# Attention over 32 images: inverse row sums spread by DMA over a DRAM buffer in place of TensorE transposes

## Chip, cores and metric

One core of a Trainium2 chip (trn2). The metric is the device time of one execution in microseconds (us), the median of several runs. The inputs are 32 images of 128 channels and 1024 tokens, float32.

## The reference, cut to what matters

```python
def _L0_conv_ref(x, gamma, beta, W_kqv, b_kqv, W_proj, b_proj):
    B, C, H, W = x.shape                       # 32, 128, 32, 32
    scale = jnp.sqrt(C)
    mean = jnp.mean(x, axis=(0, 2, 3), keepdims=True)
    var = jnp.var(x, axis=(0, 2, 3), keepdims=True)
    t = (x - mean) * jax.lax.rsqrt(var + EPS)
    t = t * gamma[None, :, None, None] + beta[None, :, None, None]
    t = t.reshape(B, C, H * W).transpose(0, 2, 1)
    kqv = t @ W_kqv.T + b_kqv
    q, k, v = jnp.split(kqv, 3, axis=-1)
    s = jnp.einsum('bnc,bmc->bnm', q, k) / scale
    attn = jax.nn.softmax(s, axis=-1)
    o = jnp.einsum('bnm,bmc->bnc', attn, v)
    o = o @ W_proj.T + b_proj
    return o.transpose(0, 2, 1).reshape(B, C, H, W) + x
```

## The kernel before

After a pass that takes the batch statistics, the kernel goes through 256 tiles of 128 queries, eight to an image; four tiles are a group, whose value sums fill one PSUM bank of 128 channels x 512 queries. For each tile TensorE makes the scores in three products of high and low parts, VectorE takes the row maximum, ScalarE the exponential with its row sum, and VectorE transposes the result in blocks of 32 (`turned`). SyncE's queue then moves the blocks to their partitions, 16 transfers per group; ScalarE and GpSimd split what lands into high and low parts, and TensorE forms the value sums, a quarter of a group in each step, 12 to 15 steps behind the group's first scores. The softmax division is put off to the value sums: the inverse row sums lie one to a partition, and four transposes against the identity lay them along the free axis on all partitions (`inv_bank`), from where ScalarE copies them to SBUF. VectorE multiplies the value sums by them into `scaled` and, one step later, adds bias and input into `x_in`, from which the result is stored. All engines run fixed programs in this order, with waits on semaphores between them.

Of the kernel before, what the change touches and what calls it, by code (L numbers as in the profile page):

```python
# [4 lines left out]
F32 = mybir.dt.float32  # L41
F32R = mybir.dt.float32r
ACT = mybir.ActivationFunctionType
ALU = mybir.AluOpType
# [16 lines left out]
PV_LAG = SLAB_LAG + GROUP + 1  # L61
ROWS_LAG = PV_LAG + 1
OUT_LAG = PV_LAG + GROUP
# [29 lines left out]

def attention_program(nc, x, gamma, beta, w_kqv, b_kqv, w_proj, b_proj, out):
    x_v = x.rearrange("b c h w -> c b (h w)")
# [5 lines left out]
    with ExitStack() as ctx:  # L101
# [39 lines left out]
        inv_sum = sb("inv_sum", [P, INVERSES])  # L141
        inv_rows = sb("inv_rows", [P, BANK])
        scaled = sb("scaled", [P, BANK])

# [4 lines left out]
        projected = [psum(f"projected{k}", [P, BANK]) for k in range(2)]  # L149
        value_sums = psum("value_sums", [P, BANK])  # L150
        inv_bank = psum("inv_bank", [P, GROUP, P])

# [29 lines left out]
        pt_low_ready = sem("pt_low_ready")  # L182
        inv_turned = sem("inv_turned")
        inv_copied = sem("inv_copied")
        highs_used = sem("highs_used")
        value_sums_ready = sem("value_sums_ready")
        value_read = sem("value_read")
        out_ready = sem("out_ready")
# [18 lines left out]
        def _(sp):  # L207
# [29 lines left out]

            def moves(group, buf, reload=None):
                for a in range(BLOCKS):
                    move(group, buf, a)  # L240
                    if a == 1 and reload:
                        reload()

            def reload(pair, parity):
# [18 lines left out]
            for g in range(PAIR_GROUPS - 1):  # L263
                moves(g, g % 2)

            with sp.Fori(1, PAIRS - 1) as pair:
                first = (pair - 1) * PAIR_GROUPS + (PAIR_GROUPS - 1)
                for parity in range(2):
                    moves(first + parity * GROUPS, 1)
                    store(pair - 1, parity)  # L270
                    moves(first + (parity * GROUPS + 1), 0, lambda: reload(pair - 1, parity))
            for parity in range(2):
                last = (PAIRS - 1) * PAIR_GROUPS - 1 + parity * GROUPS
                moves(last, 1)
                store(PAIRS - 2, parity)
                moves(last + 1, 0)
            moves(PAIRS * PAIR_GROUPS - 1, 1)
            for parity in range(2):
# [52 lines left out]
        def _(act):  # L331
# [7 lines left out]
            act.wait_ge(setup_matmul, 2)  # L339
            nc.scalar.copy(a_raw[:, :], value_sums[:, 0:CHANNELS]).then_inc(setup_done, 1)  # L340
            nc.scalar.mul(a_scaled[:, :], value_sums[:, 0:CHANNELS], float(CHANNELS) ** -0.5).then_inc(setup_done, 1)

# [59 lines left out]

            def copy_inverses(group):
                act.wait_ge(inv_turned, group + 1)

                after(act, value_read, group)

                nc.scalar.copy(by_tile(inv_rows[:, :]), inv_bank[:, :, :].rearrange("p t (a i) -> p t a i", a=BLOCKS),
                               ).then_inc(inv_copied, 1)

            def exponentials(tile, j):
# [7 lines left out]
            def step(pair, j, last=False):  # L419
                batch, parity, r = pair * 2, j // TILES, j % TILES  # L420
                for a in range(BLOCKS):
                    event = lagged(pair, j, SLAB_LAG + a)
                    if event:
                        slab_high_part(event[0] * PAIR_GROUPS + event[1], event[1] % 2, a)
                event = lagged(pair, j, ROWS_LAG)
                if event:
                    copy_inverses(event[0] * PAIR_GROUPS + event[1])
                if j >= PAIR:
                    return
                if r in V_HIGH_STEPS:  # L430
                    proj_high_part(batch + parity, BANKS + V_HIGH_STEPS.index(r), parity)
                if not (last and parity):
                    if r == HIGH_STEP:
                        u_high_part(batch + (parity + 1), 1 - parity)
                    if r in Y_HIGH_STEPS:
                        proj_high_part(batch + (parity + 1), Y_HIGH_STEPS.index(r), 1 - parity)
                exponentials(pair * PAIR + j, j)
                if r in CENTRE_STEPS and not (last and parity):
                    centre(*((pair, 1) if parity == 0 else (pair + 1, 0)), CENTRE_STEPS.index(r))
# [13 lines left out]
        def _(dve):  # L453
# [52 lines left out]
            def turn_blocks(tile, group, j):  # L506

                buf, t = j // GROUP % 2, j % GROUP
                if t == 0:

                    for a in range(BLOCKS):
                        after(dve, moved[a], (group - 1) * MOVE_COUNT)
                dve.wait_ge(exp_ready, tile + 1)
                nc.vector.transpose(turned[:, buf, :, :, t, :].rearrange("p q m i -> p m q i"),  # L514
                                    probs[:, j % PROBS, :].rearrange("p (m q j) -> p m q j", m=TILES, q=BLOCKS),
                                    ).then_inc(turned_ready, 1)
                nc.vector.reciprocal(inv_sum[:, j % INVERSES:j % INVERSES + 1],
                                     row_sum[:, j % SMALL:j % SMALL + 1]).then_inc(inv_ready, 1)

            def scale_values(group):  # L520
                dve.wait_ge(value_sums_ready, group + 1)
                dve.wait_ge(inv_copied, group + 1)

                after(dve, out_ready, group)
                nc.vector.tensor_tensor(scaled[:, :], value_sums[:, :], inv_rows[:, :], ALU.mult).then_inc(value_read, 1)  # L525

            def output(group, pair, parity, half):

                dve.wait_ge(value_read, group + 1)
                o = x_in[:, bass.ds(x_slot(pair, parity) + half * BANK, BANK)]  # L530
                nc.vector.scalar_tensor_tensor(out=o, in0=scaled[:, :], scalar=out_bias[:, :], in1=o,  # L531
                                               op0=ALU.add, op1=ALU.add).then_inc(out_ready, 1)

            def step(pair, j, first=False, last=False):
                batch, parity, r = pair * 2, j // TILES, j % TILES
                if j < PAIR:
                    row_max(pair * PAIR + j, j)
                event = lagged(pair, j, OUT_LAG - 1)
                if event:
                    scale_values(event[0] * PAIR_GROUPS + event[1])  # L540
                event = lagged(pair, j, OUT_LAG)
                if event:
                    output(event[0] * PAIR_GROUPS + event[1], event[0], event[1] // GROUPS, event[1] % GROUPS)

# [32 lines left out]
        def _(pe):  # L577
# [4 lines left out]
            nc.tensor.transpose(projected[0][:, 0:CHANNELS], wp_in[:, :], ident[:, :]).then_inc(setup_matmul, 1)  # L582
            nc.tensor.matmul(value_sums[:, 0:CHANNELS], wq, wk, start=True, stop=True).then_inc(setup_matmul, 1)

# [47 lines left out]

            def spread_inverses(group, g):

                pe.wait_ge(inv_ready, (group + 1) * GROUP)

                after(pe, inv_copied, group)
                for t in range(GROUP):
                    slot = (g * GROUP + t) % INVERSES
                    done = nc.tensor.transpose(inv_bank[:, t, :], inv_sum[:, slot:slot + 1].to_broadcast([P, P]), ident[:, :])  # L640
                done.then_inc(inv_turned, 1)


            VALUE_PASSES = ((v_high, pt_high), (v_low, pt_high), (v_high, pt_low))
# [4 lines left out]
            def value_quarter(group, batch, g, q):  # L649

                buf, vbuf = g % 2, g // GROUPS
                for n in range(q * QUARTER, (q + 1) * QUARTER):
                    v, pt, t = VALUE_PRODUCTS[n]
                    if n == 0:

                        pe.wait_ge(pt_high_ready, (group + 1) * BLOCKS)
                        pe.wait_ge(proj_low, batch * CHUNKS + CHUNKS)
                        after(pe, value_read, group)
                    if n == LOW_FROM:

                        pe.wait_ge(pt_low_ready, (group + 1) * BLOCKS)
                    done = nc.tensor.matmul(value_sums[:, :], v[:, vbuf, t * CHANNELS:(t + 1) * CHANNELS], pt[:, buf, :, t, :],  # L662
                                            start=(n == 0), stop=(n == len(VALUE_PRODUCTS) - 1))
# [5 lines left out]
            def step(pair, j, last=False):  # L669
# [3 lines left out]
                for q in range(GROUP):  # L673
                    event = lagged(pair, j, PV_LAG + q)
                    if event:
                        group = event[0] * PAIR_GROUPS + event[1]
                        if q == 0:
                            spread_inverses(group, event[1])
                        value_quarter(group, event[0] * 2 + event[1] // GROUPS, event[1], q)
# [32 lines left out]
```

## Time and profile before

| | before |
|---|---|
| time, median of 3 runs | 945.84 us (945.82 to 945.89) |
| span of the profiled execution | 943.8 us |
| PE (TensorE matmul) busy | 858.2 us, 91% |
| DVE (VectorE) busy | 874.0 us, 93% |
| ACT (ScalarE) busy | 721.6 us, 76% |
| POOL (GpSimd) busy | 702.2 us, 74% |
| queue of SyncE, share of the 16 DMA engines | 75.8% |
| chain that ended last | PE 32%, DVE 22%, issue 17%, SPq 11%, POOL 8%, DMA 6% |

A row of the profile gives the line of the kernel, the engine, the operation with its output and inputs and their shapes, how often it ran, then its busy time and the mean of one in ns, then the idle time of the engine just before these instructions and which engine's work ended most of it. PEld is TensorE's weight load, SPq the queue of SyncE. Matmuls overlap in the records, so their means are longer than the time by which one follows another.

### The profile page before, as it was taken

Reading aid. Unit: us, or ns where it says so; the run is one execution under the profiler, and the core shown is the slowest. Engines: PE = TensorE matmul, PEld = TensorE weight load, DVE = VectorE, ACT = ScalarE, POOL = GpSimd, SP = SyncE. Lnnn points to the kernel's source line nnn. Section 1 sums busy time; section 2 is a strip of 40 time slices with the busy share of each in tenths; the row PEclk is TensorE's granted clock in tenths of the full one; section 3 lists DMA queues with packets and bytes.
Section 4 is the critical chain, followed back from the end, with each engine's and each line's share of the span. In section 5 each row is a group of like instructions: output and inputs, shape, how many; then the busy total and the mean of one; then the engine's idle time right before and its main releaser. Section 6 shows DMA issues by size and latency. Waiting matters only on the chain.

```text
span 943.8 us, 15046 instructions
## 1 busy us (share of the span) xinstructions
PE 858.2 (91%) x4045; PEld 700.7 (74%) x4045; DVE 874.0 (93%) x1100; ACT 721.6 (76%) x1069; POOL 702.2 (74%) x325
## 2 busy tenths in 40 slices
PE   1067999999999999999999999999999999998996
PEld 1045888887888788888878788888887888887874
DVE  7979999999999999999999999999999999998983
ACT  1058887888888888888888888888888888887772
POOL 0015788878777888887778888877788888776875
PEclk9999999999999999999999999999999999999998
DMA  9917677887777778877777788777777887777684
GB/s 340 410 62 179 152 194 193 218 203 184 192 184 191 193 194 215 207 186 189 187 187 194 194 212 210 187 188 190 185 192 194 209 213 190 185 192 177 151 198 121
DMA packets 64255, 185.05 MB, mean 196 GB/s; under 512 B 18673, under 2 KB 19185, under 8 KB 64241
## 3 DMA queue, kind: packets, MB, share of 16 engines
q1 hardware_dynamic: 62976, 184.62, 75.8%
q10 hardware_dynamic: 1264, 0.27, 0.1%
q8 instruction: 6, 0.10, 0.0%
q14 instruction: 9, 0.07, 0.0%
HBM read 33.82 MB, written 16.78 MB: 54 GB/s over the span
## 4 chain that ended last, share of the span: by engine, by line
PE 32%; DVE 22%; issue 17%; SPq 11%; POOL 8%; DMA 6%; ACT 3%; DVEq 1%; ACTq 0%; POOLq 0%
PE value_sums L662 13%; SPq L234 10%; DVE turned L514 8%; DVE neg_max L503 7%; DMA pt_raw<-turned 5%; PE scores L628 5%; POOL pt_low L306 5%; PE scores L629 4%; PE scores L630 4%; POOL u_low L296 3%; DVE x_in L531 3%; PE projected L613 3%; DVE stats L461 2%; ACT pt_high L401 1%; DMA turned<-in_x 1%
## 5 line engine op out<-in xcount | busy, mean ns | idle before, releaser
L306 POOL TENSOR_TENSOR pt_low<-pt_raw,pt_high 128x1024 fp32r<-128x1024 f32 x256 | 613.4, 2409 | 167.3 <-ACT pt_high L401 139.8
L416 ACT ACTIVATE probs<-scores,neg_max 128x1024 f32<-128x1024 f32 x256 | 286.4, 1119 | 155.0 <-DVE neg_max L503 153.4
L503 DVE TENSOR_REDUCE neg_max<-scores 128x1 f32<-128x1024 f32 x256 | 309.7, 1210 | 34.4 <-PE scores L630 34.2
L514 DVE STREAM_TRANSPOSE turned<-probs 128x1024 f32<-128x1024 f32 x256 | 315.2, 1231 | 1.2 <-DMA pt_raw<-turned 1.2
L401 ACT CAST pt_high<-pt_raw 128x1024 fp32r<-128x1024 f32 x256 | 266.7, 1042 | 6.6 <-DMA pt_raw<-turned 6.6
L628 PE MATMUL scores<-u_high,y_high 128*128 128x512 f32 x512 | 211.2, 413 | 21.1 <-ACT probs L416 18.6
L629 PE MATMUL scores<-u_low,y_high 128*128 128x512 f32 x512 | 201.1, 393 | 0.0
L630 PE MATMUL scores<-u_high,y_low 128*128 128x512 f32 x512 | 200.5, 392 | 0.0
L662 PE MATMUL value_sums<-pt_high,v_high 128*128 128x512 f32 x512 | 146.5, 409 | 6.0 <-issue 2.8
L628 PEld LDWEIGHTS scores<-u_high,y_high 128*128 128x128 f32 x512 | 96.7, 189 | 56.5 <-ACT probs L416 36.3
L662 PE MATMUL value_sums<-pt_high,v_low 128*128 128x512 f32 x512 | 137.4, 391 | 0.0
L662 PE MATMUL value_sums<-pt_low,v_high 128*128 128x512 f32 x512 | 136.6, 389 | 0.1
L296 POOL TENSOR_TENSOR u_low<-u,u_high 128x512 fp32r<-128x512 f32 x62 | 93.3, 1505 | 48.6 <-ACT u_high L379 48.6
L630 PEld LDWEIGHTS scores<-u_high,y_low 128*128 128x128 f32 x512 | 96.4, 188 | 21.7
L662 PEld LDWEIGHTS value_sums<-pt_high,v_low 128*128 128x128 f32 x512 | 97.0, 189 | 20.7
L662 PEld LDWEIGHTS value_sums<-pt_low,v_high 128*128 128x128 f32 x512 | 96.0, 188 | 20.8 <-POOL pt_low L306 0.5
L662 PEld LDWEIGHTS value_sums<-pt_high,v_high 128*128 128x128 f32 x512 | 92.9, 192 | 24.0 <-issue 3.9
L629 PEld LDWEIGHTS scores<-u_low,y_high 128*128 128x128 f32 x512 | 96.8, 189 | 17.1
L531 DVE SCALAR_TENSOR_TENSOR x_in<-scaled,out_bias,x_in 128x512 f32 (+1 forms) x64 | 108.4, 1693 | 0.1
L613 PEld LDWEIGHTS projected<-v_weight,u 128*128 128x128 f32 x512 | 66.9, 191 | 5.1
L613 PE MATMUL projected<-v_weight,u 128*128 128x128 f32 x512 | 67.3, 274 | 0.0
L525 DVE TENSOR_TENSOR scaled<-value_sums,inv_rows 128x512 f32<-128x512 f32 x64 | 43.8, 685 | 19.5 <-PE value_sums L662 9.4
(64 smaller groups left out, 619.1 us busy)
## 6 DMA issues: line engine op xcount, KB each, us to landing
pt_raw<-turned SPq DMA_DIRECT2D x1024, 128.0 KB, 2.5
turned<-in_x SPq DMA_DIRECT2D x32, 512.0 KB, 8.8
x_in<-in_x SPq DMA_DIRECT2D x32, 512.0 KB, 4.7
out_dram<-x_in SPq DMA_DIRECT2D x32, 512.0 KB, 2.9
w_in<-in_w_kqv ACTq DMA_DIRECT2D x1, 192.0 KB, 4.3
wp_in<-in_w_proj ACTq DMA_DIRECT2D x1, 64.0 KB, 5.3
col_in<-in_b_kqv ACTq DMA_DIRECT2D x2, 0.5 KB, 10.7
col_in<-in_gamma ACTq DMA_DIRECT2D x1, 0.5 KB, 7.6
```

Source lines behind the costliest of these rows:

```text
L296: nc.gpsimd.tensor_tensor(u_low[:, buf, s], u[:, buf, s], u_high[:, buf, s].bitcast(F32), ALU.subtract).then_inc(u_low_ready, 1)
L306: nc.gpsimd.tensor_tensor(slab(pt_low[:, buf, a]), pt_raw[:, a, :], slab(pt_high[:, buf, a]).bitcast(F32), ALU.subtract).then_inc(pt_low_r ...
L401: nc.scalar.copy(pt_high[:, buf, a].rearrange("p m i -> p (m i)"), pt_raw[:, a, :]).then_inc(pt_high_ready, 1)
L416: nc.scalar.activation(probs[:, j % PROBS, :], scores[j % 2][:, :], ACT.Exp, bias=neg_max[:, s:s + 1], scale=1.0, accum_out=row_sum[:, s:s ...
L503: nc.vector.tensor_reduce(neg_max[:, j % SMALL:j % SMALL + 1], scores[j % 2][:, :], axis=AX.X, op=ALU.max, negate=True).then_inc(max_ready, 1)
L514: nc.vector.transpose(turned[:, buf, :, :, t, :].rearrange("p q m i -> p m q i"), probs[:, j % PROBS, :].rearrange("p (m q j) -> p m q j", ...
L531: nc.vector.scalar_tensor_tensor(out=o, in0=scaled[:, :], scalar=out_bias[:, :], in1=o, op0=ALU.add, op1=ALU.add).then_inc(out_ready, 1)
L613: done = nc.tensor.matmul(bank[:, t * CHANNELS:(t + 1) * CHANNELS], u[:, buf, token:token + P], v_weight[:, :], start=True, stop=True)
L628: nc.tensor.matmul(o, y_high[:, buf, rows], u_high[:, buf, s], start=True, stop=False)
L629: nc.tensor.matmul(o, y_high[:, buf, rows], u_low[:, buf, s], start=False, stop=False)
L630: done = nc.tensor.matmul(o, y_low[:, buf, rows], u_high[:, buf, s], start=False, stop=True)
L662: done = nc.tensor.matmul(value_sums[:, :], v[:, vbuf, t * CHANNELS:(t + 1) * CHANNELS], pt[:, buf, :, t, :], start=(n == 0), stop=(n == l ...
```

## The change

The four transposes on TensorE, their PSUM bank and ScalarE's copy go. VectorE takes one reciprocal of four columns per group instead of one per tile. SyncE stores the four columns (128 x 4) to a DRAM buffer after the group's moves, and, in the middle of the next group's moves, reads the 512 values back onto all 128 partitions. The value sums alternate between two PSUM banks; VectorE scales them in place there, and the add, now in the same step as the scaling, reads them from PSUM.

```diff
-        inv_rows = sb("inv_rows", [P, BANK])
-        scaled = sb("scaled", [P, BANK])
+        inv_rows = sb("inv_rows", [P, 2, BANK])
 
         stat_in = turned.rearrange("p b q m t i -> p (b q m t i)").rearrange("p (k n) -> p k n", k=STAT_SLOTS)
 
 
         scores = [psum(f"scores{k}", [P, TOKENS]) for k in range(2)]
         projected = [psum(f"projected{k}", [P, BANK]) for k in range(2)]
-        value_sums = psum("value_sums", [P, BANK])
-        inv_bank = psum("inv_bank", [P, GROUP, P])
+        value_sums = [psum(f"value_sums{k}", [P, BANK]) for k in range(2)]
...
+            def store_inverses(group, g):
+
+                sp.wait_ge(inv_ready, group + 1)
+                sp.sem_inc(sp_waits)
+                slot = g % (INVERSES // GROUP) * GROUP
+                sp.dma_start(inverses[g % 2], inv_sum[:, slot:slot + GROUP]).then_inc(inv_stored[g % 2], 16)
+
+            def spread_inverses(group, g):
+
+                sp.wait_ge(inv_stored[g % 2], (group - g % 2) * 8 + 16)
+                sp.sem_inc(sp_waits)
+
+                after(sp, scaled_ready, group - 1)
+                sp.sem_inc(sp_waits)
+                row = inverses[g % 2].rearrange("p t -> (p t)").partition_broadcast(P)
+                sp.dma_start(inv_rows[:, g % 2, :], row).then_inc(inv_spread[g % 2], 16)
+
+            def moves(group, g, reload=None, first=False):
                 for a in range(BLOCKS):
-                    move(group, buf, a)
+                    move(group, g % 2, a)
+                    if a == 1 and not first:
+                        spread_inverses(group - 1, (g - 1) % PAIR_GROUPS)
                     if a == 1 and reload:
                         reload()
+                store_inverses(group, g)
...
-            def copy_inverses(group):
-                act.wait_ge(inv_turned, group + 1)
-
-                after(act, value_read, group)
-
-                nc.scalar.copy(by_tile(inv_rows[:, :]), inv_bank[:, :, :].rearrange("p t (a i) -> p t a i", a=BLOCKS),
-                               ).then_inc(inv_copied, 1)
...
-                nc.vector.reciprocal(inv_sum[:, j % INVERSES:j % INVERSES + 1],
-                                     row_sum[:, j % SMALL:j % SMALL + 1]).then_inc(inv_ready, 1)
-
-            def scale_values(group):
+                if t == GROUP - 1:
+                    first = j - t
+                    nc.vector.reciprocal(inv_sum[:, first % INVERSES:first % INVERSES + GROUP],
+                                         row_sum[:, first % SMALL:first % SMALL + GROUP]).then_inc(inv_ready, 1)
+
+            def scale_values(group, g):
                 dve.wait_ge(value_sums_ready, group + 1)
-                dve.wait_ge(inv_copied, group + 1)
-
-                after(dve, out_ready, group)
-                nc.vector.tensor_tensor(scaled[:, :], value_sums[:, :], inv_rows[:, :], ALU.mult).then_inc(value_read, 1)
+                dve.wait_ge(inv_spread[g % 2], (group - g % 2) * 8 + 16)
+
+                sums = value_sums[g % 2].rearrange("p (a t i) -> p a t i", a=BLOCKS, t=GROUP)
+                nc.vector.tensor_tensor(sums, sums, inv_rows[:, g % 2, :].rearrange("p (a i t) -> p a t i", a=BLOCKS, t=GROUP),
+                                        ALU.mult).then_inc(scaled_ready, 1)
 
             def output(group, pair, parity, half):
-
-                dve.wait_ge(value_read, group + 1)
+                group_bank = half % 2
+
+                dve.wait_ge(scaled_ready, group + 1)
                 o = x_in[:, bass.ds(x_slot(pair, parity) + half * BANK, BANK)]
-                nc.vector.scalar_tensor_tensor(out=o, in0=scaled[:, :], scalar=out_bias[:, :], in1=o,
+                nc.vector.scalar_tensor_tensor(out=o, in0=value_sums[group_bank][:, :], scalar=out_bias[:, :], in1=o,
...
-                event = lagged(pair, j, OUT_LAG - 1)
-                if event:
-                    scale_values(event[0] * PAIR_GROUPS + event[1])
                 event = lagged(pair, j, OUT_LAG)
                 if event:
+                    scale_values(event[0] * PAIR_GROUPS + event[1], event[1])
...
-            def spread_inverses(group, g):
-
-                pe.wait_ge(inv_ready, (group + 1) * GROUP)
-
-                after(pe, inv_copied, group)
-                for t in range(GROUP):
-                    slot = (g * GROUP + t) % INVERSES
-                    done = nc.tensor.transpose(inv_bank[:, t, :], inv_sum[:, slot:slot + 1].to_broadcast([P, P]), ident[:, :])
-                done.then_inc(inv_turned, 1)
...
-                        after(pe, value_read, group)
+                        after(pe, out_ready, group - 1)
                     if n == LOW_FROM:
 
                         pe.wait_ge(pt_low_ready, (group + 1) * BLOCKS)
-                    done = nc.tensor.matmul(value_sums[:, :], v[:, vbuf, t * CHANNELS:(t + 1) * CHANNELS], pt[:, buf, :, t, :],
+                    done = nc.tensor.matmul(value_sums[g % 2][:, :], v[:, vbuf, t * CHANNELS:(t + 1) * CHANNELS], pt[:, buf, :, t, :],
...
+    inverses = nc.dram_tensor("inverses", (2, P, GROUP), F32, kind="Internal").ap()
```

## Rows read from the trace of the kernel before

**Rows 1.** Groups by line, 300 to 700 us (x, busy us, mean ns, idle us before).

```profile
L503 DVE TENSOR_REDUCE neg_max<-scores 128x1 f32<-128x1024 f32 x119 | 143.9, 1209 | 14.6 <-PE scores L630 14.6
L628 PE MATMUL scores<-u_high,y_high 128*128 128x512 f32 x238 | 97.7, 410 | 7.7 <-ACT probs L416 7.7
L531 DVE SCALAR_TENSOR_TENSOR x_in<-scaled,out_bias,x_in 128x512 f32 x30 | 50.0, 1666 | 0.0
L493 DVE SCALAR_TENSOR_TENSOR y_low<-projected,y_bias,y_high 128x512 fp32r<-128x512 f32 x30 | 21.8, 727 | 0.0
L525 DVE TENSOR_TENSOR scaled<-value_sums,inv_rows 128x512 f32<-128x512 f32 x30 | 20.5, 684 | 2.0
```

**Rows 2.** Chain that ended last, 440 to 560 us (start us, us, what).

```profile
440.47 0.44 PE inv_bank L640 x4
```

**Rows 3.** Page, DMA queues (packets, MB, share) and issues (KB each, us to landing).

```profile
q1 hardware_dynamic: 62976, 184.62, 75.8%
...
pt_raw<-turned SPq DMA_DIRECT2D x1024, 128.0 KB, 2.5
```

More of the change, by code:

```diff
@@ L61 @@
 PV_LAG = SLAB_LAG + GROUP + 1
-ROWS_LAG = PV_LAG + 1
 OUT_LAG = PV_LAG + GROUP
@@ L91, in lagged, with attention_program @@
     return (pair, g) if g >= 0 else (pair - 1, g + PAIR_GROUPS)
-def attention_program(nc, x, gamma, beta, w_kqv, b_kqv, w_proj, b_proj, out):
+def attention_program(nc, x, gamma, beta, w_kqv, b_kqv, w_proj, b_proj, inverses, out):
     x_v = x.rearrange("b c h w -> c b (h w)")
@@ L182, in attention_program @@
         pt_low_ready = sem("pt_low_ready")
-        inv_turned = sem("inv_turned")
-        inv_copied = sem("inv_copied")
+        inv_stored = [sem(f"inv_stored{k}") for k in range(2)]
+        inv_spread = [sem(f"inv_spread{k}") for k in range(2)]
         highs_used = sem("highs_used")
         value_sums_ready = sem("value_sums_ready")
-        value_read = sem("value_read")
+        scaled_ready = sem("scaled_ready")
         out_ready = sem("out_ready")
@@ L236, in move @@
                                  ).then_inc(moved[a], 16)
-            def moves(group, buf, reload=None):
+            def store_inverses(group, g):
[11 more added lines that the diff above has]
+            def moves(group, g, reload=None, first=False):
                 for a in range(BLOCKS):
-                    move(group, buf, a)
+                    move(group, g % 2, a)
+                    if a == 1 and not first:
+                        spread_inverses(group - 1, (g - 1) % PAIR_GROUPS)
                     if a == 1 and reload:
                         reload()
+                store_inverses(group, g)
             def reload(pair, parity):
@@ L263, in _ @@
             for g in range(PAIR_GROUPS - 1):
-                moves(g, g % 2)
+                moves(g, g, first=(g == 0))
             with sp.Fori(1, PAIRS - 1) as pair:
@@ L268, in _ @@
                 for parity in range(2):
-                    moves(first + parity * GROUPS, 1)
+                    moves(first + parity * GROUPS, (parity * GROUPS - 1) % PAIR_GROUPS)
                     store(pair - 1, parity)
-                    moves(first + (parity * GROUPS + 1), 0, lambda: reload(pair - 1, parity))
+                    moves(first + (parity * GROUPS + 1), parity * GROUPS, lambda: reload(pair - 1, parity))
             for parity in range(2):
                 last = (PAIRS - 1) * PAIR_GROUPS - 1 + parity * GROUPS
-                moves(last, 1)
+                moves(last, (parity * GROUPS - 1) % PAIR_GROUPS)
                 store(PAIRS - 2, parity)
-                moves(last + 1, 0)
-            moves(PAIRS * PAIR_GROUPS - 1, 1)
+                moves(last + 1, parity * GROUPS)
+            moves(PAIRS * PAIR_GROUPS - 1, PAIR_GROUPS - 1)
+            spread_inverses(PAIRS * PAIR_GROUPS - 1, PAIR_GROUPS - 1)
             for parity in range(2):
@@ L339, in _ @@
             act.wait_ge(setup_matmul, 2)
-            nc.scalar.copy(a_raw[:, :], value_sums[:, 0:CHANNELS]).then_inc(setup_done, 1)
-            nc.scalar.mul(a_scaled[:, :], value_sums[:, 0:CHANNELS], float(CHANNELS) ** -0.5).then_inc(setup_done, 1)
+            nc.scalar.copy(a_raw[:, :], value_sums[0][:, 0:CHANNELS]).then_inc(setup_done, 1)
+            nc.scalar.mul(a_scaled[:, :], value_sums[0][:, 0:CHANNELS], float(CHANNELS) ** -0.5).then_inc(setup_done, 1)
             act.wait_ge(setup_done, 3)
@@ L424, in step @@
                         slab_high_part(event[0] * PAIR_GROUPS + event[1], event[1] % 2, a)
-                event = lagged(pair, j, ROWS_LAG)
-                if event:
-                    copy_inverses(event[0] * PAIR_GROUPS + event[1])
                 if j >= PAIR:
@@ L537, in step @@
                     row_max(pair * PAIR + j, j)
-                event = lagged(pair, j, OUT_LAG - 1)
-                if event:
-                    scale_values(event[0] * PAIR_GROUPS + event[1])
                 event = lagged(pair, j, OUT_LAG)
                 if event:
+                    scale_values(event[0] * PAIR_GROUPS + event[1], event[1])
                     output(event[0] * PAIR_GROUPS + event[1], event[0], event[1] // GROUPS, event[1] % GROUPS)
@@ L582, in _ @@
             nc.tensor.transpose(projected[0][:, 0:CHANNELS], wp_in[:, :], ident[:, :]).then_inc(setup_matmul, 1)
-            nc.tensor.matmul(value_sums[:, 0:CHANNELS], wq, wk, start=True, stop=True).then_inc(setup_matmul, 1)
+            nc.tensor.matmul(value_sums[0][:, 0:CHANNELS], wq, wk, start=True, stop=True).then_inc(setup_matmul, 1)
             pe.wait_ge(setup_done, 1)
@@ L676, in step @@
                         group = event[0] * PAIR_GROUPS + event[1]
-                        if q == 0:
-                            spread_inverses(group, event[1])
                         value_quarter(group, event[0] * 2 + event[1] // GROUPS, event[1], q)
@@ L707 @@
     dram = [nc.dram_tensor(name, a.shape, F32, kind="ExternalInput").ap() for name, a in arrays.items()]
+    inverses = nc.dram_tensor("inverses", (2, P, GROUP), F32, kind="Internal").ap()
     out = nc.dram_tensor("out_dram", arrays["in_x"].shape, F32, kind="ExternalOutput").ap()
-    attention_program(nc, *dram, out)
+    attention_program(nc, *dram, inverses, out)
     ran = run_bass_kernel_spmd(nc, [arrays], core_ids=[0])
```

## The prediction

> Where the change acts, two engines bound the loop together. In the 400 us from 300 to 700, VectorE waits 14.6 us ahead of its row maxima and TensorE 7.7 us ahead of its first score product [rows 1]; both are otherwise full, and the chain of waits passes from one to the other.
>
> The change takes four transposes per group off TensorE. They hold the queue for 0.44 us [rows 2], so 64 groups give 28 us. ScalarE loses one copy per group, which is not on the path. On VectorE the add takes 1666 ns with both large operands in SBUF; the same operation with its first operand in PSUM takes 727 ns (y_low), and the add will now read PSUM [rows 1]. That frees 64 x 0.94 = 60 us, less if writing the scaled sums to PSUM makes the 684 ns multiply longer. Three of four reciprocals go as well. VectorE therefore frees more than TensorE, and TensorE's 28 us should be what arrives. Two banks also let the first value product start without the previous scaling, worth a few us more.
>
> Against it stand two more transfers per group on the queue of SyncE. The broadcasts write 256 KB each, 16.8 MB in all; at the queue's own rate, 184.62 MB in 75.8% of the span, that is 65 us of the sixteen engines, 7% of the span, beside 64 stores of tiny rows [rows 3]. A transfer lands in 2.5 us [rows 3] and has about two groups of time, so the rows aren't waited for; but the moves behind a broadcast land later, and I put 3 us on that. The sum: 945.8 - 28 - 3 + 3 = 918 us.
>
> The strongest way to slower is that queue: if the moves behind each broadcast come so late that every group loses 0.6 us more than it gains, the time is about 955 us.
>
> I predict 918 us, with a range of 902 to 940 us; faster by over 0.2% with chance 0.87, within 0.2% 0.04, slower 0.09.

## The result and the profile after

The changed kernel takes 931.29 us (930.29 to 933.06) beside 945.87 us before, a ratio of 0.9848 (0.9833 to 0.9862): 14.6 us faster. The prediction's 918 us lies 13 us below; its gain of 28 us is about twice the measured one.

The page after, in its rows on the queue, on the chain that ended last and on the issues of transfers:

```profile
span 929.7 us, 14500 instructions
...
q1 hardware_dynamic: 81408, 201.54, 83.2%
...
issue 20%; DVE 16%; DMA 16%; SPq 15%; PE 14%; POOL 12%; ACT 6%; DVEq 1%; ACTq 0%; POOLq 0%
...
pt_raw<-turned SPq DMA_DIRECT2D x1024, 128.0 KB, 2.8
...
x_in<-in_x SPq DMA_DIRECT2D x32, 512.0 KB, 6.2
inv_rows<-inverses SPq DMA_DIRECT2D x64, 256.0 KB, 3.9
out_dram<-x_in SPq DMA_DIRECT2D x32, 512.0 KB, 3.6
inverses<-inv_sum SPq DMA_DIRECT2D x64, 2.0 KB, 3.5
```

TensorE held 32% of the chain before and holds 14% now; DMA and SyncE's queue went from 17% to 31%. The queue carries 16.9 MB more. A move lands in 2.8 us at the median, where it took 2.5 [rows 3], and a load of the next input in 6.2 us, where it took 4.7.

The groups by line after, 300 to 700 us (x, busy us, mean ns, idle us before and what ended it), answering to [rows 1]:

```profile
L485 DVE STREAM_TRANSPOSE turned<-probs 128x1024 f32<-128x1024 f32 x120 | 147.9, 1233 | 20.1 <-DMA pt_raw<-turned 20.1
L383 ACT CAST pt_high<-pt_raw 128x1024 fp32r<-128x1024 f32 x121 | 126.1, 1042 | 12.8 <-DMA pt_raw<-turned 12.7
L474 DVE TENSOR_REDUCE neg_max<-scores 128x1 f32<-128x1024 f32 x121 | 145.8, 1205 | 7.5 <-PE scores L603 7.5
L601 PE MATMUL scores<-u_high,y_high 128*128 128x512 f32 x240 | 98.3, 410 | 6.9 <-ACT probs L390 5.4 <-DVE y_low L464 1.2
L498 DVE TENSOR_TENSOR value_sums<-value_sums,inv_rows 128x512 f32<-128x512 f32 x30 | 32.6, 1085 | 0.0
L355 ACT ACTIVATE u<-x_in,bn 128x512 f32 x30 | 24.3, 811 | 11.0 <-DMA x_in<-in_x 11.0
L506 DVE SCALAR_TENSOR_TENSOR x_in<-value_sums,out_bias,x_in 128x512 f32 x30 | 22.5, 752 | 5.0 <-DVE value_sums L498 2.9
```

The transpose in the kernel before, in the same stretch:

```profile
L514 DVE STREAM_TRANSPOSE turned<-probs 128x1024 f32<-128x1024 f32 x119 | 146.5, 1231 | 0.0
```

The add fell from 1666 to 752 ns; the prediction had 727 ns from the y_low row. Two things were not predicted. The multiply rose from 684 to 1085 ns. And the transpose, which had no idle time ahead of it before, now waits 20.1 us for moves, while ScalarE waits 12.7 us for moves ahead of its casts and 11.0 us for the input of the next image.

What the wait looks like in the timeline after (start us, us, what), first VectorE and then SyncE's queue:

```profile
505.43 0.14 DVE L490 RECIPROCAL inv_sum<-row_sum 128x4 f32<-128x4 f32 x1
505.48 1.19 DVE L474 TENSOR_REDUCE neg_max<-scores 128x1 f32<-128x1024 f32 x1
508.57 1.25 DVE L485 STREAM_TRANSPOSE turned<-probs 128x1024 f32<-128x1024 f32 x1 [1.90 <-DMA pt_raw<-turned]
```

```profile
497.26 0.43 SPq L214 DMA_DIRECT2D inv_rows<-inverses  x1
498.14 0.36 SPq L175 DMA_DIRECT2D x_in<-in_x  x1
498.62 5.36 SPq L195 DMA_DIRECT2D pt_raw<-turned  x8
504.09 0.56 SPq L204 DMA_DIRECT2D inverses<-inv_sum  x1
505.67 4.96 SPq L195 DMA_DIRECT2D pt_raw<-turned  x8
```

The time from issue to landing (us), first of the eight moves issued from 498.62, then of the eight issued from 505.67, then, in the kernel before, of the eight issued from 476.70 behind an input's load alone:

```profile
DMA to landing us min/median/max: 4.3/5.1/5.9
```

```profile
DMA to landing us min/median/max: 2.4/2.5/2.8
```

```profile
DMA to landing us min/median/max: 3.4/3.9/5.2
```

`turned` has two buffers, so the first transpose of a group needs the moves of the group but one before. The eight moves behind the broadcast and the input's load are issued from 498.62 to 503.98. The last of them is issued at 503.33 and lands 5.0 us later, at about 508.3. The transpose that reuses their buffer could have started at 508.57 - 1.90 = 506.67 and starts at 508.57, just behind that landing.

There are 16 such waits from 300 to 700 us, and 15 of them come once per image, 26 to 27 us apart, where both the broadcast and the load of the next input stand ahead of the moves. Over the 400 us the moves behind both landed in 5.0 us at the median and those behind a broadcast alone in 3.0; in the kernel before, those behind a load alone landed in 3.5 us. So the late moves are those behind the broadcast and the load together.

### The profile page after: what moved, and what is told of

It is laid out like the page before. It is cut to its first block, busy times and chain, and to the rows that moved or that the text cites. A ratio compares the mean times of both kernels' runs of the same rounds, so it can differ in the third digit from the quotient of the medians.

```text
span 929.7 us, 14500 instructions
## 1 busy us (share of the span) xinstructions
PE 835.9 (90%) x3789; PEld 673.7 (72%) x3789; DVE 830.8 (89%) x908; ACT 697.9 (75%) x1005; POOL 689.6 (74%) x325
## 4 chain that ended last, share of the span: by engine, by line
issue 20%; DVE 16%; DMA 16%; SPq 15%; PE 14%; POOL 12%; ACT 6%; DVEq 1%; ACTq 0%; POOLq 0%
DMA pt_raw<-turned 13%; SPq L195 13%; POOL pt_low L288 10%; PE value_sums L624 5%; DVE neg_max L474 5%; DVE turned L485 5%; DVE value_sums L498 3%; POOL u_low L278 2%; ACT probs L390 2%; ACT pt_high L383 2%; PE scores L601 2%; PE scores L603 2%; PE scores L602 2%; DVE stats L432 2%; ACT u L355 2%
## 5 line engine op out<-in xcount | busy, mean ns | idle before, releaser
L474 DVE TENSOR_REDUCE neg_max<-scores 128x1 f32<-128x1024 f32 x256 | 308.6, 1205 | 17.1 <-PE scores L603 16.9
L624 PE MATMUL value_sums<-pt_high,v_high 128*128 128x512 f32 x512 | 139.2, 395 | 7.9 <-ACT pt_high L383 7.9
L624 PEld LDWEIGHTS value_sums<-pt_high,v_high 128*128 128x128 f32 x512 | 97.3, 190 | 29.5 <-ACT pt_high L383 8.8
L278 POOL TENSOR_TENSOR u_low<-u,u_high 128x512 fp32r<-128x512 f32 x62 | 80.0, 1291 | 48.7 <-ACT u_high L361 48.7
L498 DVE TENSOR_TENSOR value_sums<-value_sums,inv_rows 128x512 f32<-128x512 f32 x64 | 69.4, 1084 | 20.8 <-PE value_sums L624 20.8
L579 PE MATMUL projected<-u_high,a_high 128*128 128x512 f32 x64 | 29.0, 453 | 47.9 <-DVE u_low L536 34.8
```

The lines of the kernel that those rows point to most:

```text
L278: nc.gpsimd.tensor_tensor(u_low[:, buf, s], u[:, buf, s], u_high[:, buf, s].bitcast(F32), ALU.subtract).then_inc(u_low_ready, 1)
L474: nc.vector.tensor_reduce(neg_max[:, j % SMALL:j % SMALL + 1], scores[j % 2][:, :], axis=AX.X, op=ALU.max, negate=True).then_inc(max_ready, 1)
L624: done = nc.tensor.matmul(value_sums[g % 2][:, :], v[:, vbuf, t * CHANNELS:(t + 1) * CHANNELS], pt[:, buf, :, t, :], start=(n == 0), stop= ...
```

## The experiments

### Both transfers taken away

```diff
 def store_inverses(group, g):
+    if not (isinstance(group, int) and group < 2):
+        return
 def spread_inverses(group, g):
+    if not (isinstance(group, int) and group < 2):
+        return
-    dve.wait_ge(inv_spread[g % 2], (group - g % 2) * 8 + 16)
+    dve.wait_ge(inv_spread[g % 2], 16)
```

> The changed kernel (931.3 us), with its store and its broadcast of the inverse row sums only for the first two groups; all later groups are scaled by those rows, so the softmax division of the other 62 groups is left out, and no other instruction. Theory Q (the two transfers hold back the moves on SyncE's queue, and the first transpose of every second group waits for a move): about 917 us, the time that the prediction's sum gives without them; VectorE's wait for moves ahead of its transposes (20.1 us of the 400 us from 300 to 700) goes to near 0. Theory M (the multiply in place takes 1085 ns instead of 684 and VectorE sets the pace): 929 to 932 us.

Measured: 907.93 us (907.82 to 908.82), ratio to the kernel before 0.9597 (0.9581 to 0.9614). The transfers cost 931.3 - 907.9 = 23.4 us, where theory Q's 917 us would have made them 14 us, and the rest of the change gains 38 us. The stretch from 300 to 700 us (PE, PEld, DVE, ACT, POOL busy, clock, DMA share, GB/s) of the kernel before, the changed kernel and this one:

```profile
300.00:700.00 400.00, 392.38 (x1875) 322.83 (x1876) 383.38 (x477) 332.43 (x494) 327.72 (x149) 1.00 0.79 196
```

```profile
300.00:700.00 400.00, 386.48 (x1770) 312.44 (x1770) 367.42 (x391) 324.20 (x466) 323.92 (x150) 1.00 0.86 217
```

```profile
300.00:700.00 400.00, 397.79 (x1826) 322.85 (x1825) 380.25 (x404) 329.83 (x481) 335.21 (x156) 1.00 0.82 204
```

Without transfers TensorE is busy for 397.8 of 400 us and sets the time alone; with them it is down to 386.5, at the same granted clock of 1.00. VectorE's wait for moves is gone:

```profile
L489 DVE STREAM_TRANSPOSE turned<-probs 128x1024 f32<-128x1024 f32 x124 | 152.5, 1230 | 0.0
L605 PE MATMUL scores<-u_high,y_high 128*128 128x512 f32 x248 | 101.3, 408 | 0.3
```

### The broadcast to 16 partitions only

```diff
     row = inverses[g % 2].rearrange("p t -> (p t)").partition_broadcast(P)
-    sp.dma_start(inv_rows[:, g % 2, :], row).then_inc(inv_spread[g % 2], 16)
+    rows = P if isinstance(group, int) and group < 2 else 16
+    row = inverses[g % 2].rearrange("p t -> (p t)").partition_broadcast(rows)
+    sp.dma_start(inv_rows[0:rows, g % 2, :], row).then_inc(inv_spread[g % 2], 16)
```

> The changed kernel with the broadcast reaching only 16 of the 128 partitions from the third group on (32 KB instead of 256 KB); both transfers stay in their places on the queue with their waits. The rows of the other 112 partitions stay those of the first two groups, so their division is left out. Theory Q with the bytes as the cost: close to the kernel without transfers, 917 to 921 us. Theory Q with the places on the queue and the waits ahead of them as the cost: 927 to 931 us. Theory M: 929 to 932 us.

Measured: 911.7 us (909.39 to 913.19), ratio 0.9643 (0.9621 to 0.9664). The places on the queue, their waits and the tiny store cost 911.7 - 907.9 = 3.8 us; the other 19.6 us belong to the other 112 partitions of the broadcast, their bytes and packets. VectorE's wait for moves is 1.2 us where it was 20.1. The time lies under both of theory Q's ranges, which were reckoned from 917 us without transfers; of the two, the size of the broadcast is the one that costs.

### The inverse rows read as they lie

```diff
-    inv_rows[:, g % 2, :].rearrange("p (a i t) -> p a t i", a=BLOCKS, t=GROUP)
+    inv_rows[:, g % 2, :].rearrange("p (a t i) -> p a t i", a=BLOCKS, t=GROUP)
```

> The changed kernel with the multiply reading the inverse rows as they lie, and not with a step of four elements; the factors then belong to other queries, nothing else changes. If the step is what makes the multiply long, it falls from 1085 ns to about 690 ns, and theory M expects 931 less up to 64 x 0.4 = 26 us, 905 to 920 us. Theory Q expects 929 to 932 us whatever the multiply takes, since VectorE then waits longer for the moves. If the multiply stays at 1085 ns, writing to PSUM in place is what makes it long, and the time is 931 us by both.

Measured: 923.01 us (921.9 to 923.85), ratio 0.9756 (0.9737 to 0.9775). The groups by line of this kernel, 300 to 700 us:

```profile
L485 DVE STREAM_TRANSPOSE turned<-probs 128x1024 f32<-128x1024 f32 x123 | 151.5, 1232 | 24.7 <-DMA pt_raw<-turned 24.7
L498 DVE TENSOR_TENSOR value_sums<-value_sums,inv_rows 128x512 f32<-128x512 f32 x31 | 21.3, 688 | 0.0
```

The step of four elements makes the multiply long, since it takes 688 ns without it while it still writes to PSUM in place. The time falls by 8.3 us, less than the 25 us that 64 x 0.397 us makes, while the wait for moves grows from 20.1 to 24.7 us. Theory Q expected no change and is wrong in that; theory M expected 905 to 920 us and misses as well. Both limits act: the multiply's step is worth 8.3 us here, the transfers 23.4 us in the run without them.

### The two transfers added to the kernel before

```diff
+    unused_rows = sb("unused_rows", [P, 2, BANK])
 for a in range(BLOCKS):
     move(group, g % 2, a)
+    if a == 1 and not first:
+        spread_inverses(group - 1, (g - 1) % PAIR_GROUPS)   # to unused_rows
     ...
+store_inverses(group, g)
 ...
+dve.wait_ge(inv_spread[g % 2], (group - g % 2) * 8 + 16)   # ahead of the multiply
```

> The kernel before (945.9 us) with the two transfers per group added in the places that they have in the changed kernel, to a tile that nobody reads; the transposes, the copy, the multiply and the add stay as they were. Its queue waited 61 us of the 400 us from 300 to 700 for the transposes of VectorE, the two transfers take about 1 us of issue per group, 30 us in that stretch. Theory Q: the moves land later here too, 948 to 960 us. Theory M: the transfers cost nothing, 945 to 947 us.

Measured: 954.23 us (951.81 to 958.38), ratio 1.0079 (1.0048 to 1.0109), 8 us slower, as theory Q expected (interval 5 to 10 us). The profiled execution is the slowest of the four, 958.4 us. From 300 to 700 us its transposes wait for moves here too, and its add, which was 1666 ns, has become longer:

```profile
L538 DVE STREAM_TRANSPOSE turned<-probs 128x1024 f32<-128x1024 f32 x118 | 145.4, 1232 | 8.5 <-DMA pt_raw<-turned 7.0 <-ACT probs L440 1.4
L556 DVE SCALAR_TENSOR_TENSOR x_in<-scaled,out_bias,x_in 128x512 f32 x29 | 54.5, 1878 | 0.0
```

The same transfers cost 8 us where the engines set a longer period, and 23 us where they want a shorter one. How much of the 8 us comes by the longer add and how much by the waits isn't separated.

### The transposes and the copy taken from the kernel before

```diff
 def spread_inverses(group, g):
+    if not (isinstance(group, int) and group == 0):
+        return
 def copy_inverses(group):
+    if not (isinstance(group, int) and group == 0):
+        return
-    dve.wait_ge(inv_copied, group + 1)
+    dve.wait_ge(inv_copied, 1)
```

> The kernel before (945.9 us) with the four transposes on TensorE and the copy on ScalarE for the first group only; all later groups are scaled by the first group's rows, so their own division is left out. The add still reads SBUF and takes its 1666 ns. The changed kernel without its transfers took 907.9 us, 38 us under the kernel before, where the prediction had 31 us with 28 of them from the transposes. Theory T (TensorE's 28 us arrive by themselves): about 918 us. Theory V (VectorE holds part of it back until its add gets short, so the gain is the two together): 928 to 940 us, with VectorE full and TensorE waiting for the exponentials.

Measured: 929.34 us (927.83 to 929.82), ratio 0.9812 (0.9796 to 0.9829). The transposes and the copy alone give 17 us, not 28: theory V. Its waits from 300 to 700 us (us in total, times, longest us) and the add:

```profile
PE scores L630 <- ACT probs L418: 14.8, 15, 1.0
```

```profile
L533 DVE SCALAR_TENSOR_TENSOR x_in<-scaled,out_bias,x_in 128x512 f32 x30 | 50.0, 1667 | 0.0
```

TensorE waits 14.8 us for the exponentials, twice the 7.7 us of [rows 1], and VectorE is busy for 389 of 400 us. What is left of the 38 us, 21, comes from the rest of the change together: the short add, the single reciprocal and the second bank, less the longer multiply. No run takes these apart.

### The broadcast on ScalarE's queue

```diff
 # SyncE: spread_inverses removed from moves(); in store_inverses:
+    after(sp, inv_spread[g % 2], (group - g % 2) * 8)
 # ScalarE, in step(), behind the slabs' high parts:
+    event = lagged(pair, j, PV_LAG)
+    if event:
+        spread_inverses(event[0] * PAIR_GROUPS + event[1], event[1])
```

> The changed kernel (931.3 us) with the broadcast issued from ScalarE's queue in the step in which the value sums of the group begin, about one group before the rows are needed; the store stays on SyncE's queue and waits for the broadcast of two groups before. The computation is the same. Theory Q, order (the broadcast costs because moves stand behind it in one queue): 908 to 916 us. Theory Q, engines (its 256 KB take time of the sixteen DMA engines that the moves need, whatever queue holds them): 925 to 935 us, and the share of the DMA engines in use stays near 86% between 300 and 700 us.

Measured: 914.32 us (913.21 to 914.76), ratio 0.9655 (0.9639 to 0.9671), in the range of theory Q, order. The computation and the bytes are those of the changed kernel, and 17 of the 23.4 us are back. The DMA queues between 300 and 700 us (packets, MB, share) and the transpose's wait in that stretch:

```profile
q1 hardware_dynamic: 32622, 81.19, 79.9%
q10 hardware_dynamic: 4320, 7.87, 7.8%
```

```profile
L486 DVE STREAM_TRANSPOSE turned<-probs 128x1024 f32<-128x1024 f32 x124 | 152.7, 1232 | 6.7 <-DMA pt_raw<-turned 6.7
```

The engines are in use for 88% of the time, more than the 86% of the changed kernel, so their load as such isn't what cost the 17 us. What did is that the broadcast went out ahead of the moves and of the input's load, in their own queue and at that moment. This run changed the queue and also the moment of issue (a later step of the group), and doesn't tell these two apart. ScalarE's wait for the next input is gone as well (11.0 us in the changed kernel), so the 17 us aren't those of the transposes' wait alone; its casts still wait 14.3 us for moves. No run moved the input's load away from the broadcast instead.

## Why the prediction was right in direction and too large in size

The kernel got faster, 945.9 to 931.3 us, because the engines were relieved of more than the new transfers cost. The main cause of the measured 14.6 us is a difference of two terms: the relief of the engines, 38.0 us, and the two transfers per group, 23.4 us. Both are measured by one run, the changed kernel with its store and broadcast left out after the second group, at 907.9 us. The prediction's sum was 31 us less 3 us. It was 20 us short on the transfers and 7 us short on the relief, so the two misses partly cancel; that the time lies within its range of 902 to 940 us is owed in part to this.

**The price of the transfers was the step that failed.** The prediction said that the inverse rows have time enough, which is right, and that the moves behind a broadcast would land somewhat later, for 3 us in all. No working stood behind the 3 us. The price measured 23.4 us. The rows were in time although the broadcast took 4.2 us to land, not 2.5. The moves go through two buffers of transposed tiles, and the first transpose of a group waits until the moves of the group but one before have landed. In the kernel before there was no such wait from 300 to 700 us; in the changed kernel it was 20.1 us, and ScalarE waited 11.0 us for the next input besides. All but one of the 16 waits came once per image, where a broadcast (256 KB) and the load of the next input (512 KB) both stood ahead of the moves: these moves landed in 5.0 us at the median, those behind a broadcast alone in 3.0, and in the kernel before those behind a load alone in 3.5. With the broadcast cut to 16 partitions, in the same place, the kernel took 911.7 us: the places on the queue cost 4 us and the size of the broadcast 20 us. With the whole broadcast on ScalarE's queue, issued in the step in which the group's value sums begin, it took 914.3 us, although the DMA engines were in use for 88% of the stretch instead of 86%. So the cost is mostly that of standing ahead of transfers that other engines wait for, the moves and the input's load, in their queue and at that moment. Which of the two, the queue or the moment, wasn't separated, and no run moved the input's load instead.

The Trainium skill, "DMA: Bandwidth & Descriptors", section "Queues, rings and completion order", says that each DMA engine takes packets in turn from the queues that have work for it. By that, moves in SyncE's queue need not wait for the whole of a broadcast that lies in ScalarE's; the 17 us agree with it, and no run here shows the turns themselves.

The prediction's slower case had a slip in its sum: a loss of 0.6 us per group more than the gain would be 64 x 0.6 = 38 us above 945.8, 984 us. Its 955 us comes out when the 0.6 us are added to the 918 us. The measured loss is 23.4 / 64 = 0.37 us per group.

**The price depends on the period in which it is taken.** The same two transfers added to the kernel before made it 8 us slower (954.2 us), already more than the 3 us. Part of that may have come by the add, which took 1878 ns there instead of 1666. The reading that fits the runs, and that none of them tests by itself, is this. In the kernel before the period of the loop was longer, and SyncE's queue, which waited 61.2 us for transposes in 400 us, had room. Once the engines want to run 4% faster, 16 moves at about 0.6 us of issue, the buffers that they wait for and the landing times stay as they are, and the same transfers cost three times as much. In the changed kernel the queue waited 16.2 us for transposes, and 40.4 us with the transfers left out.

**The relief was sized too low.** The prediction counted 28 us for four transposes per group, which should arrive whole since VectorE frees more, and 3 us for the value products that no longer wait for the previous scaling. The relief measured 38.0 us. TensorE had been busy for 392.4 of 400 us and was busy for 397.8 with the transfers left out. Scaled to the whole run, an estimate, its idle time fell from 18 to 5 us: 13 us in place of the 3, and the other 25 us are near the 28 for the transposes. VectorE's share in this was needed: with the transposes and the copy alone taken from the kernel before it took 929.3 us, only 17 us less, as VectorE, full at 389 of 400 us with its add still at 1667 ns, held the rest back, and TensorE's wait for exponentials grew from 7.7 to 14.8 us. The short add, the single reciprocal and the second bank together, less the longer multiply, gave 21 us more.

**The add was right, by the right rows.** It was predicted to fall from 1666 ns to the 727 ns of the same operation with its first operand in PSUM, and took 752 ns. Before, single adds took between 752 and 2972 ns; after, between 750 and 755. One of 2.51 us, from 509.62 to 512.13, lay beside two subtractions of GpSimd that ended at 511.58. Where an add started first, at 495.73, it took 0.77 us, and the subtraction that GpSimd started at 495.91 took 1.74 us; after the change no subtraction of that kind took more than 1.32 us. The Trainium skill, "SBUF — State Buffer", section "SBUF: two separate sides", says that a VectorE operation with two SBUF inputs and a GpSimd operation that reads SBUF exclude each other for a whole instruction. The spread of the durations before and its absence after agree with that, on both engines.

**The multiply was missed.** The prediction allowed for more than 684 ns if writing to PSUM took longer. It took 1085 ns, for another reason: it reads the inverse rows with a step of four float32, since the DMA stores them in the order of the 128 partitions. With the rows read in order and the result still written to PSUM it took 688 ns, and the kernel 923.0 us, 8.3 us less. The Trainium skill, "SBUF — State Buffer", section "Door 1: The DMA port swizzle", tells of SBUF lines of 16 bytes that want at least two accesses each for full bandwidth; a step of four float32 touches each line once, and 1085 against 688 ns agrees. The same note counts a stride of four float32 as free; here it was not.

## What to carry to other kernels

Before work is moved from a full engine to a queue, find who waits for the transfers behind the new ones, look for large transfers that already stand there, and price them in the period that the relieved kernel will have: the same two transfers cost 8 us in the old period and 23 us in the new. A large transfer that is needed late goes to a queue, and a moment, in which nothing urgent stands behind it; that alone, queue and moment together, took this kernel from 931.3 to 914.3 us. Where two engines are both full, relieve both, and look at the innermost step of an operand that a DMA has laid down in a new order.

## What the runs showed of the hardware

- A multiply of 128 x 512 float32 with one operand read from SBUF in steps of 16 bytes took 1085 ns, and 688 ns with that operand read in order; reading and writing PSUM in place cost nothing visible (684 ns from PSUM to SBUF before).
- A broadcast of a DRAM row of 2 KB to 128 partitions landed 4.2 us after its issue at the median of the stretch, on SyncE's queue and on ScalarE's alike; cut to 16 partitions it took 2.0 us.
- The reciprocal of four columns took 135 ns where that of one took 118 ns.
- Moves of 128 KB on SyncE's queue landed 2.4 to 2.8 us after their issue with only other moves ahead of them, and 4.3 to 5.9 us behind a broadcast of 256 KB and a load of 512 KB.
- An add of 128 x 512 float32 with both large operands in SBUF took 752 to 2972 ns, and with one of them in PSUM 750 to 755 ns.
